# Cross attention on eight cores: a new order of the prologue's stages and of the first loop steps

**Profile.** The page is one execution under the profiler, slowest core; times in us unless marked ns, Lnnn a source line. Parts: engine busy times, 40 slices in busy tenths (PEclk is TensorE's granted clock), DMA queues, the critical chain, the costliest instruction groups (busy, mean ns, idle before and its releaser), DMA issues.

```text
span 153.3 us, 3211 instructions; the slowest of 8 cores (151.6 to 153.3 us)
## 1 busy us (share of the span) xinstructions
PE 144.2 (94%) x1299; PEld 107.9 (70%) x1299; DVE 95.2 (62%) x176; ACT 88.6 (58%) x177; POOL 53.1 (35%) x63
## 2 busy tenths in 40 slices
PE   7978999959988999999999999999999999999992
PEld 7953677925555677777777777787777788788761
DVE  1036954892858887677667764785776655142752
ACT  3123577816059696893974856948939754830230
POOL 4554892540003844051061051330610610618110
PEclk9999999975899999999999999999999999999998
DMA  4899400026720000000000000000000000000000
GB/s 112 179 267 303 158 26 0 0 49 169 191 78 0 2 6 0 4 0 0 0 4 0 0 4 0 0 4 0 0 4 0 2 4 0 0 4 0 0 2 21
DMA packets 4845, 6.12 MB, mean 40 GB/s; under 512 B 835, under 2 KB 4238, under 8 KB 4830
## 3 DMA queue, kind: packets, MB, share of 16 engines
q1 hardware_dynamic: 4302, 5.47, 13.1%
q10 hardware_dynamic: 528, 0.44, 1.1%
HBM read 4.55 MB, written 0.08 MB: 30 GB/s over the span
## 4 chain that ended last, share of the span: by engine, by line
PE 74%; DVE 12%; DMA 5%; ACT 3%; issue 3%; SPq 1%; DVEq 0%
PE val_ps L997 21%; PE val_ps L998 19%; PE val_ps L1000 17%; DVE mx L708 6%; DMA cT_raw<-in_ctxT 5%; PE max_ps L944 5%; PE sc_ps L967 4%; PE sc_ps L865 2%; PE max_ps L885 1%; DVE aug L636 1%; PE val_ps L865 1%; DVE k_stack L652 1%; DVE p_lo L297 1%; DVE v_parts L636 1%; PE max_ps L910 1%
## 5 line engine op out<-in xcount | busy, mean ns | idle before, releaser
L997 PE MATMUL val_ps<-aug,p_hi 128*128 128x269 f16 (+1 forms) x260 | 72.8, 284 | 1.1 <-POOL aug L303 1.1
L998 PE MATMUL val_ps<-aug,p_hi 128*128 128x269 f16 (+1 forms) x260 | 72.5, 282 | 0.0
L1000 PE MATMUL val_ps<-aug,p_lo 128*128 128x269 f16 x240 | 67.8, 282 | 0.0
L708 DVE TENSOR_REDUCE mx<-max_ps 128x2 f32<-128x800 f32 (+1 forms) x38 | 37.6, 990 | 23.6 <-PE max_ps L944 23.5
L563 ACT ACTIVATE p<-sc_ps 128x1024 f32<-128x1024 f32 (+1 forms) x40 | 34.8, 870 | 16.6 <-PE sc_ps L967 16.5
L565 ACT ACTIVATE p_hi<-sc_ps 128x1024 f16<-128x1024 f32 (+1 forms) x40 | 34.7, 868 | 0.0
L303 POOL COPY aug<-v_parts 128x208 f16<-128x208 f16 (+2 forms) x21 | 9.2, 442 | 69.2 <-PE val_ps L998 69.2
L997 PEld LDWEIGHTS val_ps<-aug,p_hi 128*128 128x128 f16 (+1 forms) x260 | 25.5, 98 | 10.4 <-issue 2.5
L998 PEld LDWEIGHTS val_ps<-aug,p_hi 128*128 128x128 f16 (+1 forms) x260 | 25.7, 99 | 3.9
L1000 PEld LDWEIGHTS val_ps<-aug,p_lo 128*128 128x128 f16 x240 | 23.8, 99 | 4.6
L297 POOL TENSOR_TENSOR p_lo<-p,p_hi 128x1024 f16<-128x1024 f32 x11 | 23.4, 2128 | 8.7 <-ACT p_hi L565 8.7
(11 more groups left out here) (127 smaller groups left out, 131.9 us busy)
## 6 DMA issues: line engine op xcount, KB each, us to landing
c_rows<-in_ctx SPq DMA_DIRECT2D x3, 512.0 KB, 10.5
cT_raw<-in_ctxT SPq DMA_DIRECT2D x2, 416.0 KB, 8.1
k_stack<-k_hi SPq DMA_DIRECT2D x8, 103.8 KB, 2.4
cT_raw<-in_ctxT SPq DMA_DIRECT2D x2, 208.0 KB, 3.7
k_stack<-k_lo SPq DMA_DIRECT2D x4, 103.8 KB, 2.4
image_sb<-in_image SPq DMA_DIRECT2D x1, 400.5 KB, 3.2
cT_raw<-in_ctxT SPq DMA_DIRECT2D x1, 349.0 KB, 8.5
values_sb<-in_values SPq DMA_DIRECT2D x1, 228.0 KB, 9.8
```

What stands on the lines that cost most here:

```text
L708: nc.vector.tensor_reduce(mx[:, :, c], max_banks(m, c)[:, :, 0:n], AX.X, ALU.max).then_inc(max_free, 1)
L997: nc.tensor.matmul(acc, hi, x_hi, start=(s == 0), stop=False)
L998: last = nc.tensor.matmul(acc, hi, x_lo, start=False, stop=(s == NT - 1))
L1000: nc.tensor.matmul(acc, p_lo[:, par, a, s, :], x_hi, start=False, stop=False)
```

**Old kernel.**

| What | Value |
|---|---|
| median of 3 runs | 154.93 us |
| profiled execution, slowest core | 155.09 us |
| its span, first to last instruction (core 7) | 153.3 us |
| spans of the 8 cores | 151.6 to 153.3 us |
| TensorE busy | 144.2 us, 94% |
| VectorE busy | 95.2 us, 62% |
| ScalarE busy | 88.6 us, 58% |
| GpSimd busy | 53.1 us, 35% |
| chain that ended last, TensorE's share | 74% |
| granted TensorE clock, core 7 in 32 to 36 us and 36 to 40 us | 0.61 and 0.54 of full |
| granted TensorE clock, core 2, whole span | 1.000 of full |

**Reference program.**

```python
def reference(x, ctx_2048, ...):             # x (4, 256, 160), context (4, 1601, 256)
    text_ehs, ip_ehs = ehs[:, :-4], ehs[:, -4:]
    q, k_t, v_t = heads(x @ W_q), heads(text_ehs @ W_k), heads(text_ehs @ W_v)      # 20 heads of 8
    probs_t = softmax(q k_t^T * 8 ** -0.5)
    text_out = probs_t v_t
    k_ip, v_ip = heads(ip_ehs @ W_k_ip), heads(ip_ehs @ W_v_ip)
    qsem, ip_n = l2norm(probs_t text_ehs), l2norm(ip_ehs)
    fused = q k_ip^T * 8 ** -0.5 + 0.5 * (qsem ip_n^T)
    ip_out = (softmax(fused) * spatial_mask) v_ip
    return (text_out + ip_out) @ W_out + b_out + x
```

**Patch.** In the prologue the score units `s 2` and `s 3` of pair 0 are issued among the last values instead of at places 1 and 4 of the first loop step. `q 1` goes to the bank `val_ps[1]` behind the last keys instead of a score bank. `rows 1` is converted behind `rows 0` on ScalarE and ahead of `k1 2` on VectorE, and `rows 2` behind the last keys on both. `k1 1` goes ahead of `m 0 2` on TensorE. On VectorE `lo 0 2`, `lo 0 3` and `m 1 0` go in among the last stages. In the loop the maxima of pair 1 take turns in `max_ps` and `sc_ps[0]`; before, only those of pair 0 did. The places of step 0 move up, and step 1 gets the places of the later steps.

```diff
--- before.py
+++ after.py
@@ -198,12 +198,12 @@
         def stages_of(text):
             return [tuple(int(w) if w.isdigit() else w for w in stage.split()) for stage in text.split(",")]
 
-        PE_ORDER = stages_of("""norms, k0 0, k1 0, k0 1, q 0, k0 2, m 0 0, m 0 1, k0 3, m 0 2, k1 1, m 0 3, v 0, turn 0, s 0, s 1, v 1,
-            k1 2, v 2, k1 3, v 3, v 4, q 1""")
-        ACT_ORDER = stages_of("""k0 0, k1 0, k0 1, q 0, k0 2, k0 3, rows 0, k1 1, v 0, s 0, v 1, k1 2, s 1, rows 1, v 2, rows 2, k1 3, v 3,
-            v 4, q 1, s 2, s 3, read 0""")
+        PE_ORDER = stages_of("""norms, k0 0, k1 0, k0 1, q 0, k0 2, m 0 0, m 0 1, k0 3, k1 1, m 0 2, m 0 3, v 0, turn 0, s 0, s 1, k1 2,
+            v 1, k1 3, v 2, s 2, v 3, s 3, v 4, q 1""")
+        ACT_ORDER = stages_of("""k0 0, k1 0, k0 1, q 0, k0 2, k0 3, rows 0, rows 1, k1 1, v 0, s 0, k1 2, s 1, v 1, k1 3, rows 2, v 2, s 2,
+            v 3, s 3, v 4, q 1, read 0""")
         DVE_ORDER = stages_of("""norms, k0 0, k1 0, weights, k0 1, q 0, k0 2, m 0 0, m 0 1, k0 3, m 0 2, m 0 3, parts 0, k1 1, turned 0, v 0,
-            lo 0 0, v 1, k1 2, rows 1, v 2, rows 2, k1 3, v 3, v 4, q 1, m 1 0, m 1 1, lo 0 2, m 1 2, lo 0 3, m 1 3, parts 1, turned 1""")
+            rows 1, k1 2, lo 0 0, v 1, k1 3, rows 2, v 2, lo 0 2, v 3, v 4, lo 0 3, m 1 0, q 1, m 1 1, m 1 2, m 1 3, parts 1, turned 1""")
         POOL_ORDER = stages_of("""power, const 1, rest, const 2, unit, identity, scale 0, rows 0, const 3, const 4, lo 1, first 0, first 1,
             values 1""")
 
@@ -217,21 +217,20 @@
             for order in (PE_ORDER, ACT_ORDER, DVE_ORDER, POOL_ORDER))
 
 
-        BANKS = {("norms",): val_ps[1][:, 512 - IP:512], ("q", 0): sc_ps[0][:, 0, :], ("q", 1): sc_ps[0][:, 0, :]}
+        BANKS = {("norms",): val_ps[1][:, 512 - IP:512], ("q", 0): sc_ps[0][:, 0, :], ("q", 1): val_ps[1]}
         BANKS.update({("k0", c): sc_ps[1][:, c % 2, :] for c in range(NCH)})
         BANKS.update({("k1", 0): val_ps[0], ("k1", 1): val_ps[1], ("k1", 2): val_ps[1], ("k1", 3): val_ps[1]})
         BANKS.update({("v", 0): val_ps[0], ("v", 1): max_ps[:, 1, :], ("v", 2): val_ps[0], ("v", 3): max_ps[:, 0, :],
                       ("v", 4): max_ps[:, 1, :]})
         BANK_BEFORE = {("k0", 2): ("k0", 0), ("k0", 3): ("k0", 1), ("v", 0): ("k1", 0), ("k1", 1): ("norms",),
-                       ("v", 2): ("v", 0), ("k1", 2): ("k1", 1), ("v", 4): ("v", 1), ("k1", 3): ("k1", 2)}
-        VALUES_AFTER = [("v", 2), ("k1", NCH - 1)]
+                       ("v", 2): ("v", 0), ("k1", 2): ("k1", 1), ("v", 4): ("v", 1), ("k1", 3): ("k1", 2), ("q", 1): ("k1", 3)}
+        VALUES_AFTER = [("v", 2), ("q", 1)]
 
         def max_banks(m, c):
 
-            return sc_ps[0] if m == 0 and c % 2 == 1 else max_ps
+            return sc_ps[0] if m < 2 and c % 2 == 1 else max_ps
 
         MAX_AFTER = {(1, 0): ("v", 4)}
-        SCORES_AFTER = {(0, 2): ("q", 1)}
 
         V_PER = 3
         V_LAST = (NT + V_PER - 1) // V_PER - 1
@@ -347,17 +346,13 @@
                         work.append((lo_places[u], 4, "lo", n, u))
 
             if m == 0:
-                work.extend([(1, 3, "s", 0, 2), (4, 3, "s", 0, 3)])
-                maximum(1, (0, 4, 7, 10), 13)
-                score(1, (15, 18, 21, 24), (20, 0, None, None))
-                maximum(2, (15, 18, 21, 24), None)
-                work.append((24, 2, "parts", 2))
-            elif m == 1:
-                work.extend([(2, 0, "turn", 2), (2, 1, "rows", 2), (3, 4, "lo", 1, 3)])
-                score(2, (4, 8, 13, 17), (9, 0, 20, 24))
-                maximum(3, (4, 8, 13, 17), 24)
+                maximum(1, (0, 2, 4, 6), 10)
+                score(1, (12, 15, 18, 21), (18, 0, None, None))
+                maximum(2, (12, 15, 18, 21), 25)
             elif m + 1 < PAIRS:
                 score(m + 1, (1, 6, 11, 16), (7, 0, 20, 24))
+                if m == 1:
+                    work.append((2, 0, "lo", 1, 3))
                 if m + 2 < PAIRS:
                     maximum(m + 2, (1, 6, 11, 16), 23)
             if m == PAIRS - 2:
@@ -821,7 +816,7 @@
                     lo_part(*name[1:])
             for m in range(PAIRS):
                 for place, _, kind, *args in sorted(step_work(m)):
-                    if m == 0 and place < 15:
+                    if m == 0 and place < 12:
                         continue
                     {"max": chunk_max, "parts": max_parts_out, "rows": max_to_rows, "lo": lo_part, "copies": ip_copies,
                      "blocks": ip_blocks, "ips": ip_scores_out}.get(kind, lambda *_: None)(*args)
@@ -844,8 +839,7 @@
 
             def q(i):
                 pe.wait_ge(wq_done, i + 1)
-                if i == 1:
-                    pe.wait_ge(exps, 1)
+                bank_free(("q", i))
                 quads = Q_QUADS[i]
                 for n in range(quads.stop - quads.start):
                     for g in range(MG):
@@ -934,10 +928,12 @@
                     pe.wait_ge(quad_in[quad], 16 * 3)
                 if (m, c) in MAX_AFTER:
                     pe.wait_ge(pro_dve, DVE_AT[MAX_AFTER[m, c]])
-                if m > 0:
+                if m > 1 or (m == 1 and c == 0):
                     pe.wait_ge(max_free, (NCH + 1) * m + c)
                 elif c > 1:
-                    pe.wait_ge(max_free, c - 1)
+                    pe.wait_ge(max_free, (NCH + 1) * m + c - 1)
+                if (m, c) == (1, 1):
+                    pe.wait_ge(exps, 3)
                 cut = M_CUT[c]
                 for a in range(2):
                     rows = slice(at + a * ROWS, at + a * ROWS + ROWS)
@@ -956,8 +952,6 @@
                 quad, at = pair_rows(m)
                 if u == 0:
                     pe.wait_ge(max_free, (NCH + 1) * (m + 1))
-                if (m, u) in SCORES_AFTER:
-                    pe.wait_ge(pro_dve, DVE_AT[SCORES_AFTER[m, u]])
                 if UNITS * m + u >= 2:
                     pe.wait_ge(exps, UNITS * m + u - 1)
                 s0, k, n = unit_slots(u)
```

**Predicted.** The prediction took TensorE, busy 94% of the span, to bound the kernel. Its terms, -1.6 - 1.2 + 0.6 + 0.4, summed to -1.8 us, so 153.1 us, range 151.8 to 154.6.

**Outcome.** Run time went down by 1.7%.

| What | Before | After |
|---|---|---|
| device time, slowest core | 154.97 us (154.74 to 155.3) | 152.31 us (152.27 to 152.54) |
| ratio | | 0.9831, 95% interval 0.9812 to 0.985 |
| span of the slowest core in the profile | 153.3 us | 150.5 us |
| spans of the 8 cores | 151.6 to 153.3 us | 148.4 to 150.5 us |

The kernel is 1.7% faster.

What follows compares the result with a forecast made beforehand.

Steps and rivals of the forecast that it cites:

- Entry waits: Loop entry: TensorE's waits of 1.13 us for GpSimd's value columns and 0.48 us for last value parts go, 1.6 us less.
- Scores ahead of the loop: Prologue and loop: scores of units 2 and 3 cost about 0.45 us before the loop, save as much inside it.
- Alternating banks and new places: First two loop steps: second pair's maxima alternate between two bank pairs, reduces run back to back, about 1.2 us less.
- Two waits at turns: First two loop steps: two waits at the turns stay after the change, 0.7 to 0.9 us each.
- count of idle: First two loop steps: TensorE idled about 3.0 us before the change.
- Delay of the third maximum and a full ScalarE: Prologue: first pair's third maximum behind the keys' product, reduce later, 0.6 us; ScalarE nearly full up to the loop, 0.4 us.
- The other side: Prologue: second rows land after 17.5 us, ScalarE waits, prologue ends 2 us later, kernel 155.5 us; chance of slower 0.13.
- The half clock: Profiled core, 32 to 40 us: half clock may vanish with the gaps or stay; no size, it widens the range.

**Why the prediction was right, and where it was wrong.**

The times below are read on TensorE from the first turn (the product that turns the first pair's maxima into rows, in the prologue) to the last turn, near the end of the loop. The entry is the part up to the loop's first value product. "Early scores" are the score units 2 and 3 of the first pair, moved from the first loop step into the prologue.

**The main cause.** The kernel is 1.7% faster, 2.7 us, mainly because TensorE no longer waits at the entry to the loop. With only the prologue's orders changed (the rows' conversion, the other queries with their bank, the key chunks) and the scores and the loop left as they were, the stretch from the first turn to the last fell from 101.73 to 99.90 us, 1.83 of the 2.44 us of the whole change. Early scores at the old places of the loop brought 0.25 us more (99.65), and alternating banks with the new places 0.36 us more (99.29).

Of these orders it is the rows' place that lets VectorE reach the third values earlier, on which the first value product waits by way of GpSimd's columns. VectorE took them up 10.08 us behind the first turn in the kernel before and 9.17 us in the changed one; with only the second rows put back late in the changed kernel it was 10.39 us. The new order of the key chunks, which that run keeps, doesn't bring them forward.

Why the rows' place costs so much shows on GpSimd and VectorE of core 3. GpSimd before the change:

```profile
26.80 2.14 POOL L297 TENSOR_TENSOR p_lo<-p,p_hi 128x1024 f16<-128x1024 f32 x1 [3.91 <-ACT p_hi L565]
30.66 1.17 POOL L310 COPY aug<-v_parts 128x72 f16<-128x72 f16 x1 [1.72 <-DVE v_parts L636]
31.77 0.51 POOL L303 COPY aug<-v_parts 128x144 f16<-128x144 f16 x1
```

VectorE before the change, same core:

```profile
27.70 2.32 DVE L636 SCALAR_TENSOR_TENSOR aug<-c_rows,aug 128x1024 f16<-128x1024 f32 x1 [2.18 <-ACT aug L543]
29.94 0.66 DVE L636 SCALAR_TENSOR_TENSOR v_parts<-val_ps,v_parts 128x492 f16<-128x492 f32 x1
30.52 1.59 DVE L636 SCALAR_TENSOR_TENSOR aug<-c_rows,aug 128x1024 f16<-128x1024 f32 x2
```

VectorE after the change, same core:

```profile
21.57 1.21 DVE L631 SCALAR_TENSOR_TENSOR aug<-c_rows,aug 128x1024 f16<-128x1024 f32 x1
```

The conversion takes 1.21 us when it runs clear of GpSimd's subtract, and 2.32 us when it starts while the subtract runs: it ends 1.08 us after the subtract does (26.80 + 2.14 = 28.94; 27.70 + 2.32 = 30.02). Then GpSimd's copy of the columns, 0.24 us in the changed kernel, takes 1.17 us beside the next conversion. The first value product waits for that chain. After the change the first of these conversions stands at 21.57 us, beside nothing on GpSimd but memsets, and takes its 1.21 us; the last ones stand ahead of the third values, and so ahead of that copy. The Trainium skill, "SBUF — State Buffer", section "Who interferes with whom", says that a VectorE instruction with two SBUF inputs contends with a GpSimd instruction that reads SBUF, and that the ports they share are held exclusively. By that rule the later one would end about its own length after the earlier, and the trace agrees: 1.08 us after, for 1.21 us alone.

**Entry waits, forecast 1.6 us less.** Right. The waits of 1.13 us for the value columns and 0.48 us for the last value parts are gone. The forecast gave one reason, that the columns stood behind the conversion; it missed that 1.1 of the conversion's 2.32 us was itself a wait.

**Scores ahead of the loop, forecast at about 0.45 us on either side, a wash.** Wrong in size. Moving units 2 and 3 ahead lengthened the entry from 11.38 to 12.30 us, 0.92 us, and shortened the loop from 88.52 to 87.35, 1.17 us. Of the 1.17 us 0.79 us is the listed wait for a low part, which the forecast never named but counted as idle of the loop. In the loop the two units had held TensorE for about 0.4 us, nearly all of it unit 2, as the short unit 3 shared its place with a maximum. They cost more than twice that between the f32 products of the prologue, and pay by 0.25 us only because of the wait.

**Alternating banks and new places, forecast 1.2 us less.** Wrong in size and in what it was put down to. On top of the rest they bring 0.36 us (87.35 to 86.99). The waits they govern were 0.73, 0.58 and 0.32 us and are now 0.54 and 1.00: 1.63 against 1.54. Two waits at turns were forecast at 0.7 to 0.9 us each, and these came in as 0.54 and 1.00. The forecast's count of idle was fair, about 3.0 us in those steps: the windows from 32 to 52 us of core 2 hold 3.41 us with the 0.48 in it, and 1.55 us after the change. What fell out of the idle of the first two steps beside the 0.48 us was mainly the 0.79 us, the work of the early scores. The other 0.27 us (0.36 less 0.09) sits in gaps too short to be listed. With the loop's old places, core 3 started the third and fourth maximum of the second pair 0.32 and 0.31 us behind the value product ahead of each, where 0.21 us is usual and all four have it in the changed kernel. That is 0.21 us; what is left sits in later gaps of under 0.1 us each. With the scores late, the new places and banks are a loss: from the prologue's orders alone the sum goes from 99.90 to 101.64 us.

**Delay of the third maximum and a full ScalarE, charged 0.6 and 0.4 us.** This step failed outright: both measured zero. TensorE (PE) and VectorE (DVE) on core 3, the third maximum and its reduce, before the change:

```profile
15.80 0.34 PE L944 MATMUL max_ps<-k_stack,q_stack 32*128 32x400 f16 x2 [0.44 <-DVE mx L708]
...
17.02 0.98 DVE L708 TENSOR_REDUCE mx<-max_ps 128x2 f32<-128x800 f32 x1
```

And after:

```profile
17.44 0.34 PE L940 MATMUL max_ps<-k_stack,q_stack 32*128 32x400 f16 x2
...
17.82 0.99 DVE L703 TENSOR_REDUCE mx<-max_ps 128x2 f32<-128x800 f32 x1
```

The two executions are compared from the product of the first pair's first maximum (13.27 us before, 14.01 us after). Behind it the third product came 3.43 us instead of 2.53, so it was delayed by 0.90 us, but its reduce came 3.81 us instead of 3.75 and the first turn 6.52 us instead of 6.60. Before the change TensorE had waited 0.44 us at this product, and the product's result had then lain until VectorE was done with the reduces and keys ahead of it; the keys' product moved into that time. ScalarE, full or not, released nothing late that TensorE waited for: no wait for it stands in the changed entry.

**The other side, 155.5 us if the second rows land late.** It didn't happen: on core 7 ScalarE started on them at 17.33 us after a wait of 0.30 us and began on the keys at 18.29. That is 0.2 us short of the 17.5 us that the forecast named as the limit; on the other cores ScalarE waited there for 0.35 us or less.

**The sum.** Forecast -1.8 us, measured -2.7, inside the range of 151.8 to 154.6 us with 152.3. Between the marks the terms read: entry and its waits -1.83 (forecast -1.6), early scores -0.25 (forecast 0), banks and places -0.36 (forecast -1.2), costs 0 (forecast +1.0), together -2.44. That the sum came near is in part luck: a gain put 0.84 us too high stood against a cost put 1.0 us too high.

**The half clock.** It was left open whether it would vanish; in the profiled execution it did. Cores before the change, span and mean granted clock:

```profile
core 6: 153.0 us, clock 1.000
core 7: 153.3 us, clock 0.975
```

And after:

```profile
core 1: 150.5 us, clock 1.000
```

It isn't the main cause of the gain. Core 3 was clear of it in the loop before and after, and its loops differ by 2.07 us. Core 6 before and core 1 after reached their first turn at 21.18 and 21.17 us, both without a loss of clock in the loop, and their spans differ by 2.5 us. The slowest cores differ by 2.8 us, so the clock accounts for about 0.3 us of it in these two executions.

**What to carry to other kernels.**

When several changes come together, undo them one at a time and also do each alone: the early scores looked worth 2.3 us when undone under the new places, and were worth 0.25 us at the old ones. Before an instruction is charged at its duration in the trace, compare it with the same shape elsewhere: a conversion of 2.32 us against 1.2 us is a wait in disguise, and moving it away from the engine it meets gives that back as well. A product moved behind other work costs only what exceeds the time in which its reader wasn't ready for it: here 0.9 us of delay cost nothing. When parts of a change pull against a common start that differs from core to core, compare from a mark behind that start.

**What the runs showed of the hardware.**

- VectorE and GpSimd held each other up by whole instructions. With the rows late, on core 7, VectorE's conversion started at 27.34 us, took 1.85 us and ended 1.09 us after GpSimd's subtract (25.97 + 2.13 us), as in the kernel before. In the changed kernel, on core 7, the conversion started at 20.46 us while another GpSimd instruction with two inputs ran, took 1.70 us and again ended 1.09 us after it (18.95 + 2.12 us). Also in the changed kernel, one of GpSimd's copies (128x144) still took 1.33 us on core 3 beside a low-part subtract on VectorE; with the scores late, beside a VectorE instruction that reads one operand from PSUM, it took 0.31 us. It ended 0.9 us ahead of the first value product and cost nothing.
- Before the change value products of cores 0, 4 and 7 took 0.43 us instead of 0.28, the lower clock level (1.2 instead of 2.4 GHz; on core 7 the granted clock of two 4 us windows was 0.61 and 0.54). It fell just behind the waits of 1.13 and 0.48 us, and their loops took 90.59, 90.57 and 91.15 us against 89.06. Five cores with the same two waits kept full clock, so the waits alone don't decide it. In the profiled execution after the change no value product ran at half clock. A short stretch at half clock cost nothing where TensorE had a wait ahead of it: with late scores under the new places, value products of cores 0, 1, 4 and 7 ran at it, and their loops took 90.25 or 90.26 us, as on core 3, which kept full clock and waited 1.64 us at the second pair's turn instead. It was not free everywhere: core 2 of the same execution, with 32 such products, took 94.99 us. The Trainium skill, "TensorE: Matmul & The Clock Gate", section "A second HAM failure mode: psum-queue depth-cycling", tells of a kernel in which short, frequent idling between groups makes the clock swing between the two levels; here it was one fall and one rise for each of three cores, so the trace shows the fall after short idling and no swinging.
- Score products (f16) set between the prologue's f32 products cost 0.92 us against about 0.4 us in the loop. On core 3 of the changed kernel the two units hold 0.32 and 0.20 us to the next start, and the three groups of value products around them take 0.10, 0.21 and 0.10 us longer to the next start than without them. Why they do wasn't tried.
- Not separated: the other queries' new bank and place, and the places of the three key chunks, both part of the 1.83 us. That the rows' place moves the third values is shown; what each of the others adds to or takes from the 0.48 us wait is not.
